# A two-round graph network on one core: one table of 74-word rows, row tables laid out before layer 0, bf16 parts read as half words

## What was changed

There is one table: block 2g holds the rows of tiles 0 to 3 and block 2g+1 those of 4 to 7 only by the place where they are loaded; the runs of the second half of a bin now begin right where the first half's end, so a bin is rounded up once. The number of groups is half the number of blocks. A row has 74 words: the vector message (12 words) is stored as its factors (4 and 3 words), and the product is taken by GpSimd in `sums`. The count, the layout and the clearing (now NB + 3 DMAs) are moved before layer 0, on PE, DVE and ACT; the copy of layer 0's output goes from ACT to DVE. In the splits the bf16 casts on ACT are gone: a part is the upper half word of the f32 in place, the rest is written as f32, and the matmul reads its moving operand at every second bf16. In `sums` DVE builds 6, 5, 6, 5 one-hots of 8 in turn, ACT the rest. In round B the split stays 6 and 2.

```diff
-VEC_AT, S_AT, SH_AT, DST_AT, ATTR_AT, ROW = 2, 14, 34, 37, 38, 86
+ATTR_AT, COUNT_AT, S_AT, TMP_AT, SH_AT, DST_AT, ROW = 1, 49, 50, 66, 70, 73, 74
-DVE_TILES = 6
+DVE_TILES = (6, 5, 6, 5)
...
-            link(ts(need, tot, float(HALF - 1), 1.0 / HALF, ALU.add, ALU.mult))
+            link(tt(both, tot[:, 0, :], tot[:, 1, :], ALU.add))
+            link(ts(own, both, float(HALF - 1), 1.0 / HALF, ALU.add, ALU.mult))
...
+            link(tt(run0[:, 1, :], run0[:, 0, :], tot[:, 0, 0:NB], ALU.add))
...
             with act.Fori(0, NB) as b:
-                for h in range(2):
-                    clear_rows(h, act.value_load(zrow[0:1, h, bass.ds(b, 1)], min_val=0, max_val=DUMP * HALF))
+                clear_rows(act.value_load(zrow[0:1, bass.ds(b, 1)], min_val=0, max_val=DUMP * HALF))
...
-                        tt(M[:, s % GPT, :, 2:14].rearrange("p t (j c) -> p t j c", c=SH),
-                           M[:, s % GPT, :, 30:34].unsqueeze(3).broadcast_to([P, TPG, NV, SH]), sh_of(s),
-                           ALU.mult).then_inc(R.msgs, 1)
...
 # sums, GpSimd
+                def vector(g, s, turn):
+                    pool.wait_ge(R.ld[s], 32 * turn + 32)
+                    pool.tensor_tensor(srow[:, s, :, X_AT:COUNT_AT].rearrange("p t (j c) -> p t j c", c=SH),
+                                       srow[:, s, :, TMP_AT:TMP_AT + NV].unsqueeze(3).broadcast_to([P, TPG, NV, SH]),
+                                       srow[:, s, :, SH_AT:SH_AT + SH].unsqueeze(2).broadcast_to([P, TPG, NV, SH]),
+                                       ALU.mult).then_inc(R.vec, 1)
-                def rest(g, s, first):
-                    pool.wait_ge(R.cast0, g + 1)
-                    pool.tensor_tensor(row_rest[:, s], srow[:, s, :, 1:1 + SW], row_parts[:, s, :, 0], ALU.subtract
+                def rest(g, s):
+                    pool.wait_ge(R.vec, g + 1)
+                    pool.tensor_tensor(srow[:, s, :, X_AT + SW:X_AT + 2 * SW], srow[:, s, :, X_AT:X_AT + SW],
+                                       srow16[:, s, :, 2 * X_AT + 1:2 * (X_AT + SW):2], ALU.subtract).then_inc(R.rest, 1)
...
 # sums, ACT
-                    act.copy(row_parts[:, s, :, 0], srow[:, s, :, 1:1 + SW]).then_inc(R.cast0, 1)
-                    act.copy(row_parts[:, s, :, 1], row_rest[:, s]).then_inc(R.cast1, 1)
...
 # sums, PE
-                                                     row_parts[:, s, 4 * h + t, :, :].rearrange("p q c -> p (q c)"),
+                                                     srow16[:, s, 4 * h + t, 2 * X_AT + 1:2 * SUM_ROW:2],
...
 # round B
-                    act.copy(bparts[:, s % 2, :, 0], bmsg[:, s % 2]).then_inc(R.cast0, 1)
-                    act.copy(bparts[:, s % 2, :, 1], brest[:, s % 2]).then_inc(R.cast1, 1)
-                                                 bparts[:, s % 2, 4 * h + t, :, :].rearrange("p q c -> p (q c)"), start=t == 0, stop=t == 3)
+                                                 bparts16[:, s % 2, 4 * h + t, 1:6 * NS:2], start=t == 0, stop=t == 3)
-                    tt(bparts[:, s % 2, :, 2], brest[:, s % 2], bparts[:, s % 2, :, 1], ALU.subtract).then_inc(R.parted, 1)
+                    tt(bparts[:, s % 2, :, 2, :], bparts[:, s % 2, :, 1, :], bparts16[:, s % 2, :, 2 * NS + 1:4 * NS:2], ALU.subtract
```

More of the change, by code:

```diff
@@ L80, in build @@
     NBI = max(NB, LO)
-    GCAP = NG + NB + 1
-    DUMP = GCAP
-    STURNS = (NG + NB + GPT - 1) // GPT
+    BLOCKS = 2 * NG + NB
+    DUMP = BLOCKS + 3
+    STURNS = (BLOCKS + 2 * GPT - 1) // (2 * GPT)
     OHW = TPG * NB
-    assert K % 4 == 0 and NB <= HB and 5 * NB <= 512 and GCAP <= 8 * P and (GCAP + 1) * HALF <= FAR
+    assert K % 4 == 0 and NB <= HB and 5 * NB <= 512 and DUMP < 2 * 8 * P and (DUMP + 1) * HALF <= FAR
     def dram(name, shape, dt=F32):
@@ L93, in build @@
     side = dram("side", (P, NG * SIDE))
-    rows_d = [dram(f"rows{h}_d", ((GCAP + 1) * HALF, ROW)) for h in range(2)]
+    rows_d = dram("rows_d", ((DUMP + 1) * HALF, ROW))
     bin_d = dram("bin_d", (2 * 8 * P,), I32)
@@ L551, in feed, with group_end, group_at @@
                         turn(it, u)
[L553 to L561, removed]
+            def group_end():
+                return sp.value_load(sum_turns[0:1, 1:2], min_val=1, max_val=(BLOCKS + 1) // 2)
+            own_group = sp.alloc_register("own_group")
+            def group_at(g, end):
+                sp.reg_mov(own_group, g)
+                sp.reg_alu(own_group, own_group, end, ALU.min)
+                return sp.snap(own_group, min_val=0, max_val=(BLOCKS + 1) // 2)
             def feed_back():
                 R = RB
-                ends = group_ends()
+                end = group_end()
                 turns = sp.value_load(sum_turns[0:1, 0:1], min_val=TURNS - 2, max_val=STURNS - 2) + 2
@@ new lines, in bin_of, with add @@
+                def bin_of(g, h):
+                    return pool.value_load(bin_sb[0:1, bass.ds(g * 2 + h, 1)], min_val=0, max_val=NB - 1)
+                def add(g, s, h, first):
+                    at = bin_of(g, h)
+                    if h == 0:
+                        pool.wait_ge(R.joined, g + 1)
+                    if h or not first:
+                        pool.wait_ge(R.added, 2 * g + h)
+                    own = node_sum[:, bass.ds(at * (4 * SW), 4 * SW)]
+                    pool.tensor_tensor(own, own, node_new[:, s % 2, h, :], ALU.add).then_inc(R.added, 1)
@@ L801, in body @@
                         g = it * GPT + s
-                        rest(g, s, first)
-                        if not (first and s == 0):
-                            last(g - 1, (s - 1) % GPT)
+                        vector(g, s, it)
                         if not (first and s < 3):
-                            add(g - 3, (s - 3) % GPT, first)
+                            add(g - 3, (s - 3) % GPT, 0, first)
+                        rest(g, s)
+                        if not (first and s < 3):
+                            add(g - 3, (s - 3) % GPT, 1, first)
+                        last(g, s)
                 pool.wait_ge(stage_set_up, 2)
@@ L813, in sums @@
                 end = last_turn * GPT + (GPT - 1)
-                last(end, GPT - 1)
                 for i in range(3):
-                    add(end - 2 + i, (GPT - 3 + i), False)
+                    for h in range(2):
+                        add(end - 2 + i, (GPT - 3 + i), h, False)
             def back():
@@ L889, in _ @@
             count_bins(PIECES - 1, True)
+            pe.wait_ge(spread_done, 1)
+            half = TPG * HB // 2
+            for i in range(2):
+                pe.matmul(wide[0][:, i, 0:half], ones[0:TPG * LO, :], spread[0:TPG * LO, i * half:(i + 1) * half],
+                          start=True, stop=True).then_inc(count_done, 1)
             pe.wait_ge(bound_out, 1)
@@ L927, in _ @@
                     sum0_window(it)
[L929 to L933, removed]
             def edges():
@@ L1038, in turn_attr @@
                         half, k = slice(64 * (t // 4), 64 * (t // 4) + 64), t % 4
-                        last = pe.matmul(banks[1][half, k * P:(k + 1) * P], brow[:, s, t, TURN_AT:ROW], ident_sb[:, :], start=True, stop=True)
+                        last = pe.matmul(banks[1][half, k * P:(k + 1) * P], brow[:, s, t, ATTR_AT:ATTR_AT + 64], ident_sb[:, :], start=True, stop=True)
                     last.then_inc(R.turned, 1)
@@ L1146, in _ @@
                     z_leave(q * ZEACH + (ZFIRST + j))
[L1148 to L1166, removed]
-            with act.If(act.value_load(any_wide[0:1, 0:1], min_val=0, max_val=1) > 0):
-                with act.Fori(0, turns) as it:
-                    out_copies(it, True)
-            with act.Else():
-                with act.Fori(0, turns) as it:
-                    out_copies(it, False)
-            root(small[:, 1, :], 2, sqrt_out)
             act.wait_ge(laid_out, 1)
@@ L1264, in sums, with hot_nodes @@
                 last_turn = act.value_load(sum_turns[0:1, 0:1], min_val=TURNS - 2, max_val=STURNS - 2) + 1
-                def cast0(g, s, turn, first):
+                def hot_nodes(g, s, turn, first):
                     act.wait_ge(R.ld[s], 32 * turn + 32)
-                    if not first:
-                        act.wait_ge(R.summed, g - (GPT - 1))
-                    act.copy(row_parts[:, s, :, 0], srow[:, s, :, 1:1 + SW]).then_inc(R.cast0, 1)
-                def cast1(g, s):
-                    act.wait_ge(R.rest, g + 1)
-                    act.copy(row_parts[:, s, :, 1], row_rest[:, s]).then_inc(R.cast1, 1)
-                def hot_nodes(g, s):
                     wait_past(act, R.hot_too, g)
-                    for t in range(DVE_TILES, TPG):
-                        last = act.activation(node_sq[:, t - DVE_TILES, :], ids512[:, :], ACT.Square, scale=-1.0,
+                    for t in range(DVE_TILES[s], TPG):
+                        last = act.activation(node_sq[:, t - DVE_TILES[s], :], ids512[:, :], ACT.Square, scale=-1.0,
```

(50 more changed lines are left out.)

177 lines of the change are left out of this document (56 added, 121 removed).

## What the kernel has to compute

```python
# 50,000 nodes x 16, 850,000 edges (400,000 random ones both ways, and 50,000 loops), sorted by dst
h = relu(layernorm(x)); x = x + L0(h)            # layer 0: W of the edge's type, summed by dst
h = relu(layernorm(x)); x = x + L1(h)            # layer 1: two rounds over the edges
# round A                                        # NS, NV, 3 = 16, 4, 3; 48 attributes an edge
w = relu(edge_attr @ w1 + b1) @ w2 + b2          # 320 weights an edge
msg_s = einsum('ei,eij->ej', h[dst], wa)
msg_v = einsum('ei,eij,ec->ejc', h[dst], wb, sh1)
out = segment_mean(concat(msg_s, msg_v), src)    # then a batch norm -> s0, v0
# round B
path_a = einsum('ei,eij->ej', s0[dst], wa)
path_b = einsum('eic,ec,eij->ej', v0[dst], sh1, wb)
node1 = segment_mean(path_a + path_b, src)       # then a batch norm
```

## Baseline

| | |
|---|---|
| time, median of 3 | 29234.77 us (29196.47 to 29259.49) |
| profiled execution, its time and its span | 29155.47 us, 29153.8 us |
| busy PE, DVE, ACT, POOL | 66%, 67%, 35%, 55% |
| one-hots of `sums` on DVE (L1716) | x5304, six a group, so 884 groups |
| multiplies of round B (L1758) | x3536, four a group, so 884 groups |
| DMAs that clear rows (L1181) | x198 |

### Profiler output for the unedited kernel

How to read it: one execution, slowest core, us unless ns; L and a number is a source line. 1 busy time by engine, 2 the same in 40 slices (tenths; PEclk the granted TensorE clock), 3 DMA queues, 4 the chain that set the end, 5 groups by cost and what they waited for, 6 DMA issues and landing times.

```text
span 29153.8 us, 483073 instructions
## 1 busy us (share of the span) xinstructions
PE 19358.2 (66%) x137837; PEld 10965.5 (38%) x137837; DVE 19538.2 (67%) x37328; ACT 10326.9 (35%) x23410; POOL 16012.5 (55%) x18227
## 2 busy tenths in 40 slices
PE   5225777777777777776666566766666666666765
PEld 2222333333333333334655333333333333333333
DVE  7124666666666666667999766666666666666667
ACT  1002333333333333335999422222222222222222
POOL 1754555555555555556777455555555555555554
PEclk6556666666666666666777677777777777777777
DMA  4222222222222222222444211111111111111111
GB/s 127 46 77 97 85 83 82 84 80 84 80 84 81 84 84 81 85 80 88 118 118 118 56 33 33 33 32 32 32 33 33 32 33 33 33 34 32 33 32 31
DMA packets 1355296, 1864.35 MB, mean 64 GB/s; under 512 B 497379, under 2 KB 1137507, under 8 KB 1298789
## 3 DMA queue, kind: packets, MB, share of 16 engines
q1 hardware_dynamic: 835620, 1342.87, 15.4%
q0 software_dynamic: 483776, 469.85, 8.1%
q10 hardware_dynamic: 35842, 50.96, 0.5%
HBM read 1452.58 MB, written 409.77 MB: 64 GB/s over the span
## 4 chain that ended last, share of the span: by engine, by line
DVE 41%; issue 21%; another core or an unknown queue 16%; PE 15%; DVEq 4%; POOL 2%; ACTq 1%; DMA 0%; SPq 0%; ACT 0%; POOLq 0%
DVE arena L1649 8%; PE wide L1053 6%; DVE arena L1716 6%; DVE arena L1767 5%; DVE arena L1640 4%; DVE arena L1774 3%; PE duo L1039 3%; DVE arena L1758 3%; DVE arena L1657 3%; PE duo L1045 2%; DVE arena L1667 2%; DVE arena L1723 2%; DVEq L1794 2%; POOL arena L622 1%
## 5 line engine op out<-in xcount | busy, mean ns | idle before, releaser
L622 POOL DMA_INDIRECT arena<-s_tab,arena x7072 | 6706.8, 948 | 6075.4 <-DMA arena<-rows_d 3448.9
L731 POOL DMA_INDIRECT rows_d<-arena x6656 | 6453.0, 970 | 5118.2 <-issue 5111.7
L1053 PE MATMUL wide<-w,arena 64*128 64x320 f32 x14144 | 3934.5, 580 | 2361.6 <-issue 1177.4
L978 PE MATMUL wide<-w,arena 64*128 64x320 f32 x13312 | 4217.2, 678 | 1774.2 <-DVE arena L1640 1060.0
L1640 DVE TENSOR_TENSOR arena<-wide,arena 128x640 f32<-128x640 f32 x3328 | 2654.3, 818 | 3447.5 <-remote 3100.9
L1758 DVE TENSOR_TENSOR arena<-wide,arena 128x640 f32<-128x640 f32 x3536 | 2824.5, 817 | 2003.2 <-remote 1251.3
L1053 PEld LDWEIGHTS wide<-w,arena 64*128 64x128 f32 x14144 | 1662.9, 227 | 3804.7 <-issue 3012.8
L978 PEld LDWEIGHTS wide<-w,arena 64*128 64x128 f32 x13312 | 1681.3, 259 | 3393.5 <-issue 2724.1
L1767 DVE TENSOR_REDUCE arena<-arena 128x32 f32<-128x640 f32 x3536 | 2781.6, 806 | 7.0 <-issue 6.4
L1649 DVE TENSOR_REDUCE arena<-arena 128x40 f32<-128x640 f32 x3328 | 2690.7, 809 | 0.0
L1039 PEld LDWEIGHTS duo<-ident_sb,arena 128*64 128x64 f32 x14144 | 1793.0, 184 | 1741.2 <-issue 1738.2
(11 more groups left out here) (208 smaller groups left out, 27825.9 us busy)
## 6 DMA issues: line engine op xcount, KB each, us to landing
arena<-rows_d SPq DMA_DIRECT2D x3536, 172.0 KB, 2.3
arena<-in_attr SPq DMA_DIRECT2D x208, 1024.0 KB
arena<-rel SPq DMA_DIRECT2D x208, 1024.0 KB
arena<-in_attr_rows SPq DMA_DIRECT2D x208, 768.0 KB
arena<-s_tab,arena POOLq DMA_INDIRECT x7072
rows_d<-arena POOLq DMA_INDIRECT x6656
rows_d<-zero ACTq DMA_DIRECT2D x198, 172.0 KB, 1.8
side<-arena SPq DMA_DIRECT2D x16, 1040.0 KB
```

Of the source, the lines that this page charges most:

```text
L622: pool.indirect_dma_start(out=dst_, out_offset=None, in_=tab, in_offset=bass.IndirectOffsetOnAxis(ap=idx, axis=0)).then_inc(signal, 16)
L731: pool.indirect_dma_start(out=rows_d[t // 4], out_offset=bass.IndirectOffsetOnAxis(ap=ui[:, s % GPT, t:t + 1], axis=0), in_=M[:, s % GPT, ...
L978: last = pe.matmul(wide[k % 2][:, j, 0:WN], hT[half, s % 2, k * P:(k + 1) * P], w2_sb[0][half, :], start=True, stop=True)
L1053: last = pe.matmul(wide[k % 2][:, j, 0:WN], bhT[half, s % 2, k * P:(k + 1) * P], w2_sb[1][half, :], start=True, stop=True)
```

## A guess before measuring

Round B was taken as DVE waiting for PE, `sums` as bound by GpSimd beside ACT. Gains of 226 - 20 + 400 + 110 = 716 us from 29,235 gave 28,520 us, range 28,230 to 28,840.

## Measured

The edit cost 3.2% of the run time.

| | before | after |
|---|---|---|
| time, median of 10 runs of each | 29244.99 us (29077.44 to 29356.38) | 30206.16 us (30113.22 to 30253.53) |
| ratio after / before | | 1.0325 (95% interval 1.0302 to 1.0348) |
| span of the profiled execution | 29153.8 us | 30144.1 us |
| lead-in, up to round A's first matmul | 2378 us | 2159 us |
| round A, 832 groups | 11,175 us | 11,206 us |

The change made the kernel slower by 3.25%. The stages (from the first to the last matmul of each, by the two traces) add up: -219 + 31 + 213 + 963 = +988 us, and the spans differ by 990. The lead-in shrank and the groups fell to 856, both as forecast. Everything lost was lost inside a group: 3.33 us a group in `sums` against 2.99, and 15.94 in round B against 14.35.

The account below looks back on a forecast made before the run.

Parts of the forecast that it names:

- three gains: Whole kernel: lead-in 226 - 20 us, fewer groups in round B 400 us, `sums` 110 us; 716 us in all.
- The lead-in: Before round A: clearing ahead of layer 0 saves some 226 us; layout and zeros beside its gathers give back some 20.
- The number of groups: Round B: 856 groups run instead of 884; 28 fewer at 14.4 us each save 400 us.
- Inside a group of round B: Round B: nothing gets shorter; DVE, 68% busy, waits for PE, whose matmuls stay; 14.4 us a group kept.
- `sums`: Stage `sums`: GpSimd at about 3.0 us a group becomes the limit beside ACT; 28 groups and a few hundredths save 110 us.
- Round A: Round A: keeps its time, as the message product that leaves DVE lies in its slack before PE.
- The way to the other side: Matmuls of `sums`: operand at every second half word doubles PE's 1.96 us; 800 us more, 29,350 with round B; slower 0.04.

## Review

### Why the prediction was wrong

The prediction was 28,520 us; 30,206 were measured, on the other side of the 29,245 of before. It added three gains and took no loss into account.

**The lead-in.** Forecast: 206 us less, as the clearing of the tables leaves the path. Measured: 219 less. This step held.

**The number of groups.** Forecast: 856 instead of 884. Measured: 856. This step held, and it is worth about 400 us in round B and 85 in `sums`.

**Inside a group of round B.** The step that failed, as it was put: "Inside a group nothing that I can see gets shorter", and so 14.4 us a group was kept and only the count changed. A group took 15.94 us, and 856 x 1.59 = 1360 us were lost against the 400 gained. What was missed stood in the profile of before: PE is free and waits for nothing ("issue") in the midst of runs of matmuls without a semaphore between them, and DVE waits for PE, 2.24 us a group. The prediction took this wait for fixed work of PE, matmuls that "stay as they are", and put what the change does to it at nothing, without a reason. It is not fixed. With one gather a group instead of eight, the kernel before takes 11.49 us a group in round B (from group end to group end; 14.30 with eight) and the changed kernel 11.44 (15.90 with eight), and DVE's wait in front of its multiplies is zero in both. So the main cause of the measured outcome is this: while GpSimd's gathers run, PE's signals to DVE come late, 32% of them by more than 5 us in the changed kernel against 18% before, and half of its groups take 20.1 us on average, where the others take 11.6. It is not that an engine got more work in round B. That the change did this by moving the gathers against PE's loop is the reading that fits: holding them back by a group, and nothing else, brought the changed kernel to 14.43 us a group, though in a set of runs in which the kernel before too was faster, by an estimated 0.5 us a group.

Parts of it are told apart. The new split (no casts on ACT, rests as f32 on DVE) put alone into the kernel before makes a group 0.6 us longer, 14.88, and the time 1.8% longer, though each of its operations is as short as the old ones. Taken out of the changed kernel it gives 0.3 back. With the old order of the row loads' instructions put back alone, which delays the second half's load by 0.3 us and the gathers by 0.2, the changed kernel took 28,741 us, 0.77% more than the kernel before beside it, instead of 3.25%. Holding the gathers back by one whole group, again as the only edit, gave 28,726 us, 0.72% more. Moving PE's loop in its program (15.96 us a group) and shortening the rows (1.41% more together with the new split, 1.81% with the split alone) made nothing slower. That the new order of the loads is the larger part rests on ratios of two sets of runs between which the chip's pace changed, as the changed kernel was not run in the second; by an estimate from the stages' times the kernel before itself took some 13.75 us a group there, so about 0.9 us of the 1.6 a group is what the order of the loads can account for. How 0.2 us of lead turns into the two-group rhythm, and by what path a gather makes PE late, stays open. Instructions that reach PE late were my reading, and no trace here shows them; against them as the whole of it stands that DVE waits for matmuls which PE's records show as done: 2797 of the 2902 us that DVE idles in front of its multiplies between 17,000 and 28,000 us lie behind the recorded end of the matmul waited for. The Trainium skill, "Runtime: NRT & Kernel Launch", section "Instruction fetch mechanics", has each engine's instructions fetched over a DMA queue and calls what it costs mostly hidden; whether these fetches were late here, no run shows.

**`sums`.** Forecast: 2.98 us a group would become about 2.95, with GpSimd at 3.0 us as a new limit beside ACT. Measured: 3.33, with DVE the limit. That GpSimd's work would matter was right, the way was wrong: its work was counted as a load of its own, and not as a brake on DVE. The one-hots on DVE go from 444 to 542 ns on average, because GpSimd's operations now run end to end beside them. Leaving out the new product of 96 elements gives back 99 of the 297 us that this costs; the rest is put down to the other operations' new place in time, which no run tested alone. The Trainium skill, "SBUF — State Buffer", section "Who interferes with whom", says that DVE in its two-port modes, which a tensor_scalar such as the one-hot can enter, takes turns with GpSimd on a shared port pair, each for a whole instruction. The traces agree in so far as a one-hot takes 0.26 us from start to start alone and 0.44 to 0.58 beside a GpSimd operation; in which mode the one-hots run, no trace shows.

**Round A.** Forecast: no change. Measured: 11,206 us against 11,175.

**The way to the other side.** The forecast named the matmul operand at every second half word as the strongest one. It did not happen: in `sums` these matmuls take 248 ns against 236 at a lower granted clock (0.65 against 0.74), and in round B 32 of them run in 0.97 us where nothing holds them up, against 0.98 before. The time went to the other side by a way that was not named.

### What to carry to other kernels

When an engine idles on "issue" between instructions that have no semaphore between them, that idle time is no fixed cost: ask what other traffic it moves with, and test by taking most of that traffic out. When the profile of one core names a releaser "remote", find by the program's order the instruction that was waited for and compare its record's end with the waiter's start: here that tells a late signal from late work. Work taken off an engine that is not the limit can still cost time by shifting when transfers start; where a loop has several groups in flight, look at the spread and the alternation of the groups' times, not only at their mean. Work added to GpSimd must be priced on DVE too, in the stretches in which both run.

### What the runs showed of the hardware

- With GpSimd's indirect gathers running (1.25 us from one to the next, 128 rows of 28 words each), runs of 16 or 32 independent matmuls on PE can stretch from 1.6 and 1.0 us to 9.1 and 11.5, in steps of about 0.7 us. With one gather in eight left, one group of 883 was over 12 us (12.1) in the kernel before and none of 855 in the changed kernel.
- In the same stretches PE's semaphore signals come late, by up to 19 us behind the recorded end of their matmul, while those of DVE, ACT and GpSimd come within 0.02 us. In round A, whose indirect DMAs are scatters, 44 to 46% of PE's signals are over 1 us late and under 1% over 5 us; in `sums`, which has none, all are in time. What was counted are the changes that the trace holds; it lacks some.
- Two issues of 148 KB row loads brought 0.3 us closer together (0.63 instead of 0.91) went with 15.9 instead of 14.4 us a group. The two figures are of two sets of runs, between which the kernel before gained about 0.5 us a group by estimate, so about 0.9 us of the difference is the loads'.
- The kernel before took 29,129, 28,621 and 28,521 us in three sets of runs, while its one-hots and multiplies kept their lengths: `sums`, bound by DVE, took 2640 us in the kernel before and 2637 in the kernel before with one gather, and round A 11,175 and 11,025.
- A DVE one-hot of 512 elements (f16 in, bf16 out) takes 0.26 us from start to start alone and 0.44 to 0.58 beside a GpSimd operation.
